# Denominators and normalisation of the attention output, split into two halves of the heads

### Which function is being tuned?

```python
def _L0_attn_ref(x, qkv_w, qkv_b, out_w, out_b):      # x is already layer-normed
    b, l, e = x.shape
    qkv = (x @ qkv_w.T + qkv_b).reshape(b, l, 3, NUM_HEADS, HEAD_DIM)
    qkv = jnp.transpose(qkv, (2, 0, 3, 1, 4))
    q, k, v = (qkv[0], qkv[1], qkv[2])
    q = jax.nn.relu(q) + FEATURE_EPS
    k = jax.nn.relu(k) + FEATURE_EPS
    kv = jnp.cumsum(jnp.einsum('bhld,bhle->bhlde', k, v), axis=2)
    k_cum = jnp.cumsum(k, axis=2)
    num = jnp.einsum('bhld,bhlde->bhle', q, kv)
    den = jnp.maximum(jnp.einsum('bhld,bhld->bhl', q, k_cum)[..., None], DEN_EPS)
    out = num / den
    out = jnp.transpose(out, (0, 2, 1, 3)).reshape(b, l, e)
    return out @ out_w.T + out_b

x = x + _L0_attn_ref(_layernorm(x, axis=-1), ...)
x = x + _L0_ffn_ref(_layernorm(x, axis=-1), ...)
```

### Which lines change?

The maximum, the reciprocal and the multiplication, so far one instruction each for all 16 heads, become two each, one for each bank of `o`. The first three wait for the first bank alone, the other three for the second, and all stay where they were in the order of VectorE. `den_ready`, `rden_ready` and `attn_ready` then count two for each chunk, and TensorE's waits count likewise: the transposition of `attn` for both halves, the outputs of the next chunk for the half whose bank they write.

```diff
--- before.py
+++ after.py
@@ -481,7 +481,7 @@
 
                 def transpose_attn(b, c):
 
-                    pe.wait_ge(attn_ready, upto(b, c))
+                    pe.wait_ge(attn_ready, upto(b, c, 2))
                     if c % CB < CB - 1:
 
                         pe.wait_ge(kn_copied, upto_inner(b, c))
@@ -512,7 +512,7 @@
                     par, at = place(c)
                     if not (first and c == 0):
 
-                        pe.wait_ge(attn_ready, upto(b, c - 1))
+                        pe.wait_ge(attn_ready, upto(b, c - 1, 2, half + 1))
                     if half == 0:
 
                         pe.wait_ge(v_lo_done, upto(b, c))
@@ -882,24 +882,24 @@
                     dst = all_stats[:, b] if isinstance(b, int) else all_stats[:, bass.ds(b, 1)].rearrange("p a c s -> p (a c) s")
                     dve.tensor_copy(dst, recent_stats[:, :, :]).then_inc(batch_stats, 1)
 
-                def den_max(b, c):
-
-                    dve.wait_ge(o_ready, upto(b, c, 2))
-                    dve.tensor_scalar(den[:, :, :], o[:, :, 0:HB * VW].rearrange("p a (h w) -> p a h w", w=VW)[:, :, :, D],
+                def den_max(b, c, half):
+
+                    dve.wait_ge(o_ready, upto(b, c, 2, half + 1))
+                    dve.tensor_scalar(den[:, half, :], o[:, half, 0:HB * VW].rearrange("p (h w) -> p h w", w=VW)[:, :, D],
                                       den_eps[:, 0:1], None, ALU.max).then_inc(den_ready, 1)
 
-                def den_reciprocal(b, c):
-                    dve.wait_ge(den_ready, upto(b, c))
-                    dve.reciprocal(rden[:, :, :], den[:, :, :]).then_inc(rden_ready, 1)
-
-                def normalise(b, c, first):
-                    if not (first and c == 0):
+                def den_reciprocal(b, c, half):
+                    dve.wait_ge(den_ready, upto(b, c, 2, half + 1))
+                    dve.reciprocal(rden[:, half, :], den[:, half, :]).then_inc(rden_ready, 1)
+
+                def normalise(b, c, half, first):
+                    if half == 0 and not (first and c == 0):
 
                         dve.wait_ge(at_ready, upto(b, c - 1))
-                    dve.wait_ge(rden_ready, upto(b, c))
-                    dve.tensor_tensor(attn[:, :, :].rearrange("p (a h) d -> p a h d", a=2),
-                                      o[:, :, 0:HB * VW].rearrange("p a (h w) -> p a h w", w=VW)[:, :, :, 0:D],
-                                      rden[:, :, :].unsqueeze(3).to_broadcast([P, 2, HB, D]), ALU.mult).then_inc(attn_ready, 1)
+                    dve.wait_ge(rden_ready, upto(b, c, 2, half + 1))
+                    dve.tensor_tensor(attn[:, half * HB:(half + 1) * HB, :],
+                                      o[:, half, 0:HB * VW].rearrange("p (h w) -> p h w", w=VW)[:, :, 0:D],
+                                      rden[:, half, :].unsqueeze(2).to_broadcast([P, HB, D]), ALU.mult).then_inc(attn_ready, 1)
 
                 def add_to_state(b, c, half):
 
@@ -1027,9 +1027,12 @@
                             x1_moments(b, c - 1)
                             if c == 0:
                                 keep_stats(b - 1)
-                        den_max(b, c)
-                        den_reciprocal(b, c)
-                        normalise(b, c, first)
+                        den_max(b, c, 0)
+                        den_reciprocal(b, c, 0)
+                        normalise(b, c, 0, first)
+                        den_max(b, c, 1)
+                        den_reciprocal(b, c, 1)
+                        normalise(b, c, 1, first)
                         if c < CB - 1:
                             add_to_state(b, c, 0)
                         if c % GROUP == 1 and not (last and c == CB - 1):
```

### Where does the old version spend its time?

How to read it: one execution, slowest core, us unless ns; L and a number is a source line. 1 busy time by engine, 2 the same in 40 slices (tenths; PEclk the granted TensorE clock), 3 DMA queues, 4 the chain that set the end, 5 groups by cost and what they waited for, 6 DMA issues and landing times. The chain is left out here.

```text
span 1269.9 us, 31459 instructions
## 1 busy us (share of the span) xinstructions
PE 1149.3 (91%) x10921; PEld 849.8 (67%) x10931; DVE 1041.6 (82%) x2239; ACT 549.7 (43%) x1130; POOL 700.0 (55%) x847
## 2 busy tenths in 40 slices
PE   4699999999899999999899999998999999974998
PEld 2477777777677767777677767776777777742664
DVE  5668889888789878888788889888888897757887
ACT  4344444444344434444444434443444444422553
POOL 2365556555555555666455555555566665531887
PEclk8899999999899989999899989999999999986999
DMA  5222223222232222322222223223232221240994
GB/s 215 51 60 77 78 77 88 77 78 78 69 80 78 76 83 77 83 84 76 73 76 79 76 70 81 77 77 86 76 84 84 76 84 48 52 144 27 338 339 174
DMA packets 73927, 120.87 MB, mean 95 GB/s; under 512 B 16433, under 2 KB 16945, under 8 KB 73778
## 3 DMA queue, kind: packets, MB, share of 16 engines
q1 hardware_dynamic: 72528, 117.51, 31.2%
q10 hardware_dynamic: 1250, 1.32, 0.4%
HBM read 36.97 MB, written 31.46 MB: 54 GB/s over the span
## 5 line engine op out<-in xcount | busy, mean ns | idle before, releaser
L396 POOL TENSOR_SCALAR_AFFINE_SELECT am_hi<-am_hi 128x512 f16<-128x512 f16 x256 | 173.7, 679 | 373.6 <-DVE am_lo L854 373.6
L446 PE MATMUL unit<-xt_hi,w_hi 128*128 128x256 f16 x1024 | 286.8, 280 | 19.9 <-DVE xt_lo L830 10.9
L446 PE MATMUL unit<-xt_lo,w_hi 128*128 128x256 f16 x1024 | 286.5, 280 | 0.0
L446 PE MATMUL unit<-xt_hi,w_lo 128*128 128x256 f16 x1024 | 286.2, 280 | 0.0
L374 POOL TENSOR_SCALAR q_t<-q_t,eps_scaled 128x256 f32<-128x256 f32 x128 | 118.8, 928 | 133.4 <-ACT q_t L658 133.4
L396 POOL TENSOR_SCALAR_AFFINE_SELECT am_lo<-am_lo 128x512 f16<-128x512 f16 x256 | 177.9, 695 | 0.0
L854 DVE SCALAR_TENSOR_TENSOR am_lo<-sc,am_hi 128x512 f16<-128x512 f32 x256 | 163.4, 678 | 16.8 <-ACT am_hi L685 16.4
L658 ACT ACTIVATE q_t<-unit,qk_bias_scaled 128x256 f32<-128x256 f32 x128 | 60.6, 474 | 227.5 <-PE unit L446 227.5
L685 ACT ACTIVATE am_hi<-sc 128x512 f16<-128x512 f32 x256 | 138.4, 596 | 43.2 <-PE sc L478 43.2
L446 PEld LDWEIGHTS unit<-xt_hi,w_hi 128*128 128x128 f16 x1024 | 102.8, 100 | 46.4 <-DVE xt_lo L830 17.5
L658 ACT ACTIVATE k_t<-unit,qk_bias_scaled 128x256 f32<-128x256 f32 x128 | 60.8, 475 | 132.6 <-PE unit L446 132.6
(11 more groups left out here) (150 smaller groups left out, 2765.1 us busy)
## 6 DMA issues: line engine op xcount, KB each, us to landing
stack<-qk_hi SPq DMA_DIRECT2D x512, 64.0 KB, 2.0
xs<-x SPq DMA_DIRECT2D x64, 256.0 KB, 2.7
stack<-qk_lo SPq DMA_DIRECT2D x256, 64.0 KB, 2.0
out<-res SPq DMA_DIRECT2D x64, 256.0 KB, 3.5
x_spill<-xs SPq DMA_DIRECT2D x56, 256.0 KB, 2.1
x_ring<-x_spill SPq DMA_DIRECT2D x56, 256.0 KB, 4.0
stack<-qkv_wt SPq DMA_DIRECT2D x4, 768.0 KB, 9.4
stack<-out_wt SPq DMA_DIRECT2D x1, 1024.0 KB, 13.2
```

The costliest lines, as they stand in the source:

```text
L396: ins = pool.affine_select(out=am[:, r, :, :], in_=am[:, r, :, :], compare_op=ALU.is_ge, fill=0.0, base=0, pattern=[[0, HG], [1, CHUNK]], ...
L446: mm = pe.matmul(dst[:, 0:GT], wp[:, k, f:f + P], xp[:, g % 2, k, :], start=(n == 0), stop=(n == len(terms) - 1))
```

### How fast was the old version?

| | |
|---|---|
| median of 3 runs | 1272.83 us (1271.68 to 1275.37) |
| profiled execution, its own time | 1271.68 us |
| its span | 1269.9 us |
| granted TensorE clock, mean | 0.967 |
| TensorE busy, 80 to 600 us | 493.00 of 520 us |
| VectorE busy, 80 to 600 us | 448.02 of 520 us |
| TensorE busy, 600 to 1100 us | 470.41 of 500 us |
| VectorE busy, 600 to 1100 us | 421.57 of 500 us |

### Faster or slower?

Slower: a run takes 1.1% more time than it did.

The median of the changed kernel is 1286.16 us (1285.58 to 1287.59, 4 runs), against 1272.34 us for the kernel before in the same comparison: ratio 1.0108, 95% interval 1.0094 to 1.0122. It is slower by 13.8 us.

The account below looks back on a forecast made before the run. The prediction took neither engine as the limit alone (TensorE 94% busy, VectorE 85%), with VectorE late in odd chunks. 24 odd chunks at 0.5 us gave +12 us, even chunks and batch ends nothing: 1285 us, range 1277 to 1291.

Parts of the forecast that it names:

- the sum: Whole kernel: three odd chunks in a batch, 24 in all, at 0.5 us each, so +12 us.
- The main cause: Odd chunks: VectorE is late there, so six instructions made of three put 0.5 us more on the path.
- The price of three more instructions: VectorE, each chunk: three more fixed parts of an estimated 0.15 us and one more set of gaps, 0.5 us.
- In the even chunks the state was said to come sooner: Even chunks: state updated 0.35 us sooner, 0.86 in place of 1.22, but lost in VectorE's wait for the key-value product.
- The strongest way to a faster kernel: Even chunks: outputs through normalisation to state set the pace, 32 times 0.35 us won, about 1262 us; faster had chance 0.06.
- The path was said to run over VectorE, the state and TensorE: Odd chunks: the added 0.5 us lies on VectorE, state, TensorE, and xt_lo behind them.
- the last chunk of a batch: End of each batch: no state to update there, so nothing was added.
- Even chunks are early: Even chunks: VectorE waits for the outputs, 46.4 us in all, then for the key-value product, 34.8 us in all.

### Why was the prediction right, and what its sum had wrong?

The prediction gave 1285 us, range 1277 to 1291; measured were 1286.16. Direction and size are right, the size in part by luck, since the sum left out terms of both signs. Point by point:

**The main cause.** The change turns three instructions of VectorE into six, and in odd chunks VectorE is the engine that the others wait for. There the six take 1.73 us from the first denominators to the addition to the state, where the three took 1.22, and the time from one even chunk to the next even one went from 33.90 to 34.42 us. The split in chunks 1, 3 and 5 alone made the kernel 1.05% slower (interval 0.84 to 1.26), the whole change 1.08% (0.94 to 1.22). With the change in place and one other instruction of 0.65 us (a minimum) taken out of the same run of VectorE in these three chunks, the kernel took 1272.45 us, against 1273.01 for the kernel before in the same comparison.

**The price of three more instructions** was taken as a fixed 0.15 us each and 0.05 us more of gaps, 0.5 in all. Right in its total. Their own times came to twice 221, 203 and 425 ns (maximum, reciprocal, multiplication), 1.698 us against 1.176, so 0.52 more, and the group grew by 0.51: the gaps added nothing. The parts were less even than forecast: the maximum hardly got shorter, 221 ns for 8 elements from PSUM against 231 for 16. For the multiplication the Trainium skill, in "VectorE: DVE Perf Modes", section on the TRN2 errata, gives (N + 151) / 0.96 ns for an fp32 tensor_tensor addition and 691 ns as measured at 512 elements; for 256 the formula makes 424, an estimate from it. The traces here agree, for a multiplication with one operand in PSUM: 692 and 425 ns.

**In the even chunks the state was said to come sooner, and the gain to be lost in VectorE's wait for the next key-value product.** Right. The state came sooner, 0.84 us behind the last outputs in place of 1.23, but the wait for the second key-value product went from 1.46 to 1.85 us. With the split in chunks 2, 4 and 6 alone the kernel was 0.11% from before (interval -0.02% to 0.24%), and a pause elsewhere in VectorE's work, six times 0.28 us, accounts for about as much. The strongest way to a faster kernel, 0.35 us won in each even chunk and 1262 us in all, was not there.

**The path was said to run over VectorE, the state and TensorE, with `xt_lo` behind them.** (`xt_lo` is the low part of the normalised input of a later pair of chunks. TensorE waits for it in most pairs, a few microseconds after its wait for the state.) This holds for `xt_lo` and not for the state. With the change in place and the first addition to the state moved ahead of the denominators in the odd chunks, TensorE's wait for the state fell from 35.7 to 2.3 us, its wait for `xt_lo` rose from 10.9 to 35.9, and the time stayed, at 1288.09 us. And with the minimum, which stands behind that addition, taken out, the wait for the state stayed at 35.7 us and the time fell by about 14. The path is VectorE's whole unbroken run of work, from the second addition to the state in an even chunk, through the odd chunk, up to `xt_lo`, the first thing it makes in the next even chunk. The larger of TensorE's two waits was the one that didn't matter.

**The sum had its count a little too high and left out the ends of the batches.** It counted three odd chunks in each of eight batches, 24 at 0.5 us, 12 us. In the last batch only chunk 1 has a layer norm ahead of its denominators; in chunks 3 and 5 VectorE waits for the outputs, and the delay didn't grow there. So it was 22 chunks at 0.52, 11.4 us. For the last chunk of a batch the prediction added nothing, because it has no state to update, and for chunk 0 nothing either. But between chunk 6 and chunk 2 of the next batch the delay grew by 9.7 us over the seven batch ends, of which chunk 1 explains 3.6, so 6.1 us were missing. Two chunks carry them. In chunk 7 VectorE is late as in the other odd ones, and TensorE waits for `attn` in place of the state: at the two batch ends outside the loop (batches 1 to 6 are passes of a loop in the program) this wait went from 0.23 to 0.74 and 0.76 us. And behind a pass of the loop VectorE is late in chunk 0 as well, behind the statistics of the batch before: with the change TensorE's matmuls wait there 0.60 us for the state, in five batches, where they hadn't. The split in chunks 7 and 0 alone cost 0.36% (0.20 to 0.52), about 4.6 us. "Even chunks are early" was read from chunk 2 and was applied to all of them. The remaining terms are 0.8 us more at the start, 1.2 us less behind chunk 2 of the last batch and 1.9 us less in the second part of the kernel. Together they make the 15.3 us by which the one trace is longer than the other; the medians differ by 13.8. That a forecast of 12 us came so near is partly luck.

**What stays open.** The partial splits (chunks 1, 3 and 5; 2, 4 and 6; 7 and 0) add up to about 20 us, the whole change to 13.8. In the straight parts of the traces they nearly add up: at the two batch ends outside the loop the parts give 0.55, 0.05 and 0.53 us, the whole 1.05 and 1.08. The trace of the split in chunks 7 and 0 was 3.3 us late at its first chunk already, for no reason that is shown. Two more things spoil the sum. The first is the batch ends inside the loop. Before the change the distance from chunk 6 to chunk 2 of the next batch already runs from 69.06 to 71.10 us in these five, for the same work. There TensorE sits idle for 2 to 3 us with nothing that the profile shows as releaser, and again for 0.5 to 1.8 us soon after; behind that its granted clock is lower (0.55 in the stretch from 745 to 750 us), and the next matmuls of 256 columns take 0.42 us in place of 0.27. The more of them do, the longer the distance: 13, 15, 17, 21 and 24 of them go with 69.06, 69.40, 69.58, 70.13 and 71.10 us. What sets that number isn't shown, and one trace of each kernel gives the share of these ends only to 2 or 3 us. The second is a pause of VectorE at one fixed place in the loop's code, between two instructions of which one needs the other, in each of six batches: 0.28 us in the splits of chunks 1, 3 and 5 alone and of 2, 4 and 6 alone, and 0.36 in the kernel without the minimum. In the first two it lengthened the way from chunk 4 to chunk 6 by about 0.25 us, 1.5 us in all in each. The kernel before, the change and the split in chunks 7 and 0 have none. Its cause isn't shown.

### What carries over to other kernels?

Before splitting an operation so that its first half starts earlier, ask two things: does the engine wait for what the operation reads, and does something wait for its result? Ask both for every kind of iteration, the first and last of a loop included. Here neither the odd chunks (no to the first) nor the even ones (no to the second) gained. Where the engine comes to it late, the split is pure cost, here 0.17 us for each more instruction.

When two waits of one engine follow the same run of another, the longer is not by itself the path: shorten each alone, or ask what the other would do if it were gone. Here the later of the two, 0.44 us against 1.50, was the one that set the time: it took up whatever was taken off the first.

### What did the runs show of the hardware that was not expected?

Three VectorE instructions that depend on each other took 1.33 us, up to the start of the next one, where each counted its semaphore up by two, and 1.22 where by one; the instructions' own times were the same. Only the steps between them grew, from 0.26 to 0.33 us and from 0.36 to 0.39 (the last step, 0.60 to 0.61, hardly). The steps between them were so in nearly all of the undivided chunks of three kernels, against three kernels that counted by one. In 21 to 24 chunks this is some 2.5 us, part of why the split in chunks 2, 4 and 6 alone looked 0.44% slower in that form and 0.11% without.

A small change of the program moved a pause of 0.28 to 0.46 us into one fixed place of VectorE's loop code, in all six batches that run in the loop: between the maximum and the reciprocal of chunk 7 in two versions, inside the layer norm in three others, nowhere in five (the kernel before and the change among them). That is 1.7 to 2.8 us of idle time in all, which a comparison of two versions of this kernel can contain; the line of VectorE waiting for itself shows it.

At each pass of the batch loop TensorE sat idle for 2.1 to 2.9 us with nothing shown as releaser. Behind it the granted clock fell to the lower level, 1.2 GHz (0.55 of full speed as the mean from 745 to 750 us), for 13 to 24 of the matmuls of 256 columns in the kernel before, which took 0.42 us and started 0.21 apart, in place of 0.27 and 0.11. The same work, from chunk 6 to chunk 2 of the next batch, took 69.06 to 71.10 us there.
